# A language-model tower on one core: the v product of batch 2 in the place of unused products, and group copies ahead of the exps

## The chip, the core and the metric

The kernel runs on one core of a Trainium2 chip. The core has engines that run side by side, each through its own queue of instructions: TensorE (PE in the profile, PEld for its loads of the stationary operand), VectorE (DVE), ScalarE (ACT), GpSimd (POOL) and SyncE (SP, which here only issues DMAs). They wait for one another by semaphores. The metric is the device time of one execution in microseconds (us), the median of several runs; lower is better.

## What is computed

The reference, cut to its core (8 sequences of 256 tokens, width 256, 16 heads of 16, 8 experts):

```python
h = embeddings[x]                                  # one-hot product in the reference
y = layernorm(h)
q, k, v = split(y @ w_qkv)                         # 16 heads of 16
q = q * cos + rotate_half(q) * sin                 # the same for k
attn = softmax(einsum("bhqd,bhkd->bhqk", q, k) * 16 ** -0.5)
h = h + merge(einsum("bhqk,bhkd->bhqd", attn, v)) @ w_proj
z = layernorm(h)
chosen = argmax(einsum("bsh,eh->bse", z, gate_w))
out = h + z + expert_w[chosen] @ z                 # per token
```

## The kernel before

Every engine has a program of its own, written out in Python, and the programs meet at semaphores. A batch is one sequence: 256 tokens as two tiles of 128. To keep float32 accuracy at the speed of the rounded type, operands are split into a high and a low part, and a product is three matmuls (high by high, high by low, low by high) for each of two halves of the contraction (`product`, L488).

All engines run through the same steps b = 0, 1, ..., each of 16 slots s. In step b several batches are in flight: the exps and outputs of batch b, the raw scores of batch b + 1 (for their row maxima), the projections of batches ahead, the output projection, norm and gate of batch b - 1, and the experts of batch b - 2. Tables (FRONT, EARLY, TWO, FOUR, POST, LAST) say for each stage in which slot, relative to its batch, it is issued; batch 2 goes by TWO. What precedes step 0 is listed by hand at the end of each engine's program, down to the unused products.

PE's part. In each even slot `visit(b, s // 2)` multiplies one pair of heads: per half two matmuls of scores with the maximum already taken off (into t_pair, L640), which the exps of ACT read, and two of raw scores of the next batch (into s_pair, L599), which DVE reduces to row maxima (L1030). A visit waits for the exps and maxima of the visit before. `outputs(b, g)` (L676, slots 5, 9, 13 and slot 1 of the next step) multiplies four heads' exps by v into o_bank, columns 0 to 255. `max_transpose` (L620) turns the maxima of eight heads into columns 256 to 511 of the same bank; for u = 0 it comes in slot 10 of steps 0 and 1 and in slot 11 later, and it waits (o_ok) until ACT has copied group 1 of the step's outputs. `project_qk` and `project_v` are the products with w_qkv. `x_transpose` (L506), `on_transpose` (L698) and `y_transpose` (L714) turn the normed x, the normed outputs and the second norm. `fill(o, n)` (L494) multiplies weights by weights n times into a bank that nobody reads afterwards: products whose result is unused. In step 0 one to four of them follow every visit.

ACT's part. In each even slot `exp(b, v)` does the two exps of a visit (L894). All its other work is the helper `copy` (L843): `values` puts v where the outputs read it, `outputs(b, g)` moves a group from o_bank to o_t, `max_row` moves the turned maxima (SP sends them on by DMA to the operands of the next exps), `o_high`, `x_high` and `y_high` make high parts; DVE makes the low parts from them (`x_low` L1001, `o_low` L1053). Each engine takes its instructions strictly in the order written.

DVE splits the maxima into high and low parts (`max_split`, L1037 a CAST and L1039 a subtraction) and norms x (`f_norm_b`, L995, writes xn). POOL adds the two halves of the rotation (L406), computes the low parts of the expert weights (L429) and the reciprocal standard deviations (L388, L414).

Before the change, v of batch 2 is projected in slot 7 of step 0 into f_bank, after the low parts of k are done (qkl_ok); `values(2)` copies it in the same slot.

Of the kernel before, what the change touches and what calls it, by code (L numbers as in the profile page):

```python
# [36 lines left out]
def tower(nc, x, emb, w_qkv, w_proj, gate_w, expert_w, rope, ramp, out):  # L37
# [12 lines left out]
    with ExitStack() as ctx:  # L50
# [84 lines left out]
        f_bank = bank("f_bank")  # L135
        o_bank = bank("o_bank")
        m_bank = bank("m_bank")
        e_bank = bank("e_bank")
# [10 lines left out]
        xt_ps, xh_ok, xl_ok, v_ps, v_ok, qk_ps = map(sem, "xt_ps xh_ok xl_ok v_ps v_ok qk_ps".split())  # L149
# [26 lines left out]

        FRONT = dict(stats=-8, norm=-6, x=-5, x_low=-4, qk0=-3, qk1=-1, rotate0=-2, rotate1=0, t0=1, low0=2, t1=3, low1=4, v=5)
        EARLY = dict(stats=-12, norm=-9, x=-7, x_low=-6, qk0=-5, qk1=-4, rotate0=-3, rotate1=-2, t0=0, low0=1, t1=2, low1=3, v=5)
        TWO = dict(rotate0=0, rotate1=1, t0=2, low0=3, t1=4, low1=5, v=7)
        FOUR = dict(FRONT, stats=-10, norm=-8, x=-7, x_low=-6, qk0=-5, rotate0=-3, qk1=-2, v=-3)  # L180
        POST = dict(o0=2, o1=4, norm0=3, norm1=5, on=6, o_low=7, proj=8, residual=9, stats=10, g_norm=11,
                    y=12, y_low=13, gate=14, gate_t=15, choose=15)
# [6 lines left out]
        def front(k, what):  # L189
            table = {2: TWO, 3: EARLY, 4: FOUR}.get(k, FRONT)  # L190
            return SLOTS * (k - 2) + table[what] if k > 1 and what in table else None
# [8 lines left out]
        def here(b, k):  # L200

            return 0 <= b + k < NB
# [12 lines left out]
            return m_bank if k in (1, 2) else f_bank  # L215

        def v_bank(k):
            return o_bank if k < 2 else e_bank if k == 4 else f_bank

        def x_parts(k):  # L220
            return (y_h[0], y_l[0]) if k == 1 else (x_h, x_l)
# [258 lines left out]
        def _(pe):  # L480
# [10 lines left out]
            def fill(o, n):  # L491

                for i in range(n):
                    mm(o[:, :], wqkv_h[:, 0, 0:P], wqkv_h[:, 0, 0:512], start=True, stop=True)  # L494
# [14 lines left out]
            def project_v(b, tiles=range(NT)):  # L509
                if tiles[0] > 0:  # L510
                    pass
                elif b == 4:
                    wait(pe, xl_ok, b + 1)
                    wait(pe, on_ok, NT)
                elif b >= 2:
                    wait(pe, qkl_ok, (b - 1) * NT + NT)
                elif b == 1:
                    wait(pe, v_ok, b)
                else:
                    pe.wait_ge(z_in, z_copied(1, 3))  # L520
                x_h, x_l = x_parts(b)
                for t in tiles:
                    m = product(v_bank(b)[:, t * D:(t + 1) * D], lambda c: x_h[:, c, t, :], lambda c: x_l[:, c, t, :],
                                lambda c: wqkv_h[:, c, 2 * D:3 * D], lambda c: wqkv_l[:, c, 2 * D:3 * D])
                if tiles[-1] == NT - 1:
                    m.then_inc(v_ps, 1)
# [86 lines left out]
            def max_transpose(b, u):  # L613

                wait(pe, o_ok, (b - 1) * GROUPS + (4 if u else 2))
                if b == 0:
                    pe.wait_ge(v_ok, 2)
                wait(pe, ml_ok, b * 2 + u + 1)
                for t in range(NT):
                    m = tr(o_bank[0:16, N + t * P:N + (t + 1) * P].bitcast(F32R),  # L620
                           max_parts[:, u, t, :, :, :].rearrange("p i a j -> p (i a j)"), ident_r[:, :])
                m.then_inc(mt_ps, 1)
# [126 lines left out]
            def step(b, p):  # L749
                for s in range(SLOTS):  # L750
                    g_at = SLOTS * b + s
                    if s % 2 == 0:
                        visit(b, s // 2)
                        if b == 0:
                            fill(m_bank, 3 if s == 0 else 4 if s == 2 else 1)
                    if here(b, 0) and s == 3:
                        max_transpose(b, 1)
                    if here(b, 1) and s == maxima_slot(b + 1):
                        max_transpose(b + 1, 0)
                    for k in batches(post, "o1", g_at):  # L760
                        if not last(k):
                            o_transpose(k, 1)
                    for k in batches(post, "on", g_at):
                        on_transpose(k)
                    for k in batches(post, "proj", g_at):
                        if last(k):
                            out_project(k)
                    for k in batches(post, "y", g_at):
                        y_transpose(k)
                    for k in batches(post, "gate", g_at):  # L770
                        gate(k, k % 2)
                    for k in batches(post, "gate_t", g_at):
                        gate_transpose(k)
                    for k in batches(front, "x", g_at):
                        x_transpose(k)
                    for t in range(NT):
                        for k in batches(front, f"qk{t}", g_at):
                            project_qk(k, t)
                    for t in range(NT):
                        for k in batches(front, f"t{t}", g_at):  # L780
                            qk_transpose(k, t)
                    for k in batches(front, "v", g_at):
                        project_v(k)
                    if here(b, -1) and s == 1:
                        outputs(b - 1, 3)
                    if here(b, 0) and s in (5, 9, 13):
                        outputs(b, (s - 5) // 4)
                    if here(b, -2) and unit_in(b, s) is not None:
                        experts(b - 2, p, unit_in(b, s), expert_banks(b - 2))
                    for k in batches(post, "o0", g_at):  # L790
                        o_transpose(k, 0)
                        if last(k):
                            o_transpose(k, 1)
                    for k in batches(post, "proj", g_at):
                        if not last(k):
                            out_project(k)
# [36 lines left out]
            fill(m_bank, 1)  # L833
            visit(-1, 7)
            project_qk(2, 1, [1])
            fill(m_bank, 2)
            steps(step)


        @block.scalar  # L840
        def _(act):
# [8 lines left out]
            def values(b):  # L850
                wait(act, v_ps, b + 1)
                copy(vals[b % VALS][:, :, :, 0:HD], v_bank(b)[:, :].rearrange("p (t h d) -> p t h d", t=NT, h=NH)).then_inc(v_ok, 1)
# [36 lines left out]
            def exp(b, v):  # L889
                if v % 2 == 0:  # L890
                    wait(act, o_ps, b * GROUPS + v // 2 - 1)
                for half in range(2):
                    wait(act, t_ps, b * NH + 2 * v + half + 1)
                    nc.scalar.activation(probs[:, (2 * v + half) % RING, :, :].rearrange("p c n -> p (c n)"), t_pair[:, half, :],  # L894
                                         ACT.Exp, scale=SCALE).then_inc(exp_ok, 1)

            def outputs(b, g):
                wait(act, o_ps, b * GROUPS + g + 1)
                if g == 0:
                    wait(act, ot_ps, b * NT)  # L900
                copy(o_t[:, g, :], o_bank[:, 0:N]).then_inc(o_ok, 1)
# [20 lines left out]
            def step(b, p):  # L922
                for s in range(SLOTS):
                    g_at = SLOTS * b + s
                    if here(b, 0) and s % 2 == 0:
                        exp(b, s // 2)
                    if here(b, 0) and s == 3:
                        max_row(b, 1)
                    if here(b, -1) and s == 1:
                        outputs(b - 1, 3)  # L930
                    for k in batches(front, "x", g_at):
                        x_high(k)
                    if here(b, 0) and s in (6, 10, 14):
                        outputs(b, (s - 6) // 4)
                    for k in batches(post, "on", g_at):
                        o_high(k)
                    for t in range(NT):
                        for k in batches(front, f"t{t}", g_at):
                            qk_high(k, t)
                        for k in batches(front, f"low{t}", g_at):  # L940
                            qk_high_again(k, t)
                    for k in batches(front, "v", g_at):
                        values(k)
                    if here(b, 1) and s == maxima_slot(b + 1):
                        max_row(b + 1, 0)
                    for k in batches(post, "y", g_at):
                        y_high(k, k % 2)
                    for k in batches(post, "gate", g_at):
                        gate_row(k)
                    if b < 2 and s % 4 == 1:  # L950
                        expert_weights(4 * b + s // 4)
# [309 lines left out]
```

## Time and profile before

| what | us |
|---|---|
| median of 3 runs (303.13 to 305.42) | 303.5 |
| the profiled execution, by the same clock | 303.43 |
| its span, first to last instruction | 301.6 |
| PE busy | 278.1 |
| DVE busy | 242.2 |
| ACT busy | 132.5 |

A profile holds one execution. Times within it are counted from the start of its span. Its rows say how long an instruction or a run of alike ones took, and in brackets how long the engine had been idle and whom it waited for. Matmuls are pipelined: one is listed with 0.28 or 0.39 us, but the next begins 0.12 or 0.23 us after it. A line number can be that of a helper (L488, L843), so the tile's name says which use it is.

### The profile page before, as it was taken

The numbers are of one execution on the slowest core, as the hardware profiler recorded it, in microseconds if no ns is written. First come the engines' busy times: TensorE is split into PE (matmuls) and PEld (weight loads), VectorE is DVE, ScalarE is ACT, GpSimd is POOL, SyncE is SP. The second block draws the span as 40 slices with busy tenths as digits, with TensorE's granted clock in tenths as the row PEclk, the third lists the DMA queues.
The fourth block names the chain that finished last, engine by engine and source line by source line (L and its number), as shares of the span: only waits on it lengthen the run. The fifth ranks groups of instructions, "written<-read, shape, count | busy, mean of one in ns | idle before, by whom it ended". The sixth has DMA issues, their size and how long they took to land.

```text
span 301.6 us, 5654 instructions
## 1 busy us (share of the span) xinstructions
PE 278.1 (92%) x2068; PEld 199.2 (66%) x2068; DVE 242.2 (80%) x602; ACT 132.5 (44%) x271; POOL 88.7 (29%) x105
## 2 busy tenths in 40 slices
PE   2798999898898999999999999999999999999895
PEld 2577666555576676777667776777667666667584
DVE  8698899698879898879978798869888965557765
ACT  3165438667465442553336443643433455330100
POOL 5735628184334042502240132202200300210400
PEclk9999999999999999999999999999999999999999
DMA  4440625905800840176003900193010010010011
GB/s 120 147 190 8 168 51 95 132 8 98 120 1 13 147 65 2 43 120 95 4 2 90 149 12 2 37 158 54 5 36 2 2 37 3 3 35 0 0 37 35
DMA packets 10803, 17.55 MB, mean 58 GB/s; under 512 B 2024, under 2 KB 4883, under 8 KB 10648
## 3 DMA queue, kind: packets, MB, share of 16 engines
q1 hardware_dynamic: 9988, 16.62, 27.5%
q0 software_dynamic: 768, 0.55, 0.8%
q8 instruction: 17, 0.28, 0.5%
q14 instruction: 10, 0.08, 0.1%
q10 hardware_dynamic: 20, 0.02, 0.0%
HBM read 5.30 MB, written 2.10 MB: 25 GB/s over the span
## 4 chain that ended last, share of the span: by engine, by line
PE 63%; DVE 25%; ACT 5%; issue 4%; POOL 2%; DVEq 0%; POOLq 0%
PE e_bank L488 19%; PE f_bank L488 10%; PE o_bank L676 9%; DVE neg_max L1030 6%; PE t_pair L640 5%; DVE acc L1128 4%; PE s_pair L488 4%; PE m_bank L488 3%; PE s_pair L599 2%; PE m_bank L690 2%; PE m_bank L722 2%; ACT probs L894 1%; POOL h L376 1%; PE m_bank L698 1%; ACT parts L843 1%
## 5 line engine op out<-in xcount | busy, mean ns | idle before, releaser
L894 ACT ACTIVATE probs<-t_pair 128x512 f32<-128x512 f32 x128 | 69.5, 595 | 85.9 <-PE t_pair L640 85.5
L1030 DVE TENSOR_REDUCE neg_max<-s_pair 128x2 f32<-128x512 f32 x120 | 76.9, 683 | 9.7 <-PE s_pair L599 9.5
L640 PE MATMUL t_pair<-stacks 50*128 50x256 f32 x256 | 46.8, 308 | 1.6 <-DVE neg_max L1030 0.8
L640 PEld LDWEIGHTS t_pair<-stacks 50*128 50x128 f32 x256 | 32.8, 185 | 23.4 <-issue 21.5
L599 PE MATMUL s_pair<-stacks 48*128 48x256 f32 x240 | 44.8, 309 | 0.2 <-ACT stacks L843 0.2
L488 PE MATMUL e_bank<-ew_h,y_h 128*128 128x512 f32 x92 | 40.2, 437 | 1.9 <-DVE acc L1128 1.5
L1128 DVE SCALAR_TENSOR_TENSOR acc<-e_bank,mask,acc 128x256 f32<-128x256 f32 x66 | 28.9, 479 | 11.6 <-PE e_bank L488 11.5
L488 PE MATMUL e_bank<-ew_l,y_h 128*128 128x512 f32 x92 | 36.3, 395 | 0.0
L488 PE MATMUL e_bank<-ew_h,y_l 128*128 128x512 f32 x92 | 36.2, 393 | 0.0
L406 POOL TENSOR_TENSOR qk<-rope_a,rope_b 128x512 f32<-128x512 f32 x16 | 20.8, 1300 | 48.3 <-DVE rope_b L1017 48.3
L676 PE MATMUL o_bank<-probs,vals 128*32 128x256 f32 x512 | 34.3, 385 | 0.0
L599 PEld LDWEIGHTS s_pair<-stacks 48*128 48x128 f32 x240 | 31.3, 185 | 0.9 <-issue 0.4
L488 PEld LDWEIGHTS e_bank<-ew_h,y_h 128*128 128x128 f32 x92 | 17.3, 188 | 9.0 <-DVE acc L1128 3.9
L412 POOL TENSOR_SCALAR g_ve<-g_mv 128x2 f32<-128x2 f32 x8 | 2.0, 246 | 68.9 <-DVE g_mv L986 68.9
L676 PEld LDWEIGHTS o_bank<-probs,vals 128*32 128x32 f32 x512 | 13.4, 109 | 12.4 <-issue 5.4
L488 PEld LDWEIGHTS e_bank<-ew_l,y_h 128*128 128x128 f32 x92 | 17.3, 188 | 4.0
L376 POOL DMA_INDIRECT h<-in_emb,ids x16 | 17.8, 1110 | 5.6 <-issue 3.1
L843 ACT ACTIVATE o_t<-o_bank 128x256 f32<-128x256 f32 x32 | 12.5, 390 | 14.7 <-PE o_bank L676 14.7
L488 PEld LDWEIGHTS e_bank<-ew_h,y_l 128*128 128x128 f32 x92 | 17.4, 189 | 2.1
L488 PE MATMUL f_bank<-wqkv_h,x_h 128*128 128x512 f32 (+1 forms) x42 | 15.1, 360 | 0.6 <-DVE x_l L1001 0.4
L423 POOL TENSOR_TENSOR res<-acc 128x256 f32<-128x256 f32 x14 | 10.3, 735 | 16.4 <-DVE acc L1128 16.4
L488 PE MATMUL f_bank<-wqkv_h,x_l 128*128 128x512 f32 (+1 forms) x42 | 14.3, 341 | 0.0
(182 smaller groups left out, 554.5 us busy)
## 6 DMA issues: line engine op xcount, KB each, us to landing
stacks<-parts SPq DMA_DIRECT2D x36, 256.0 KB, 6.8
ew_raw<-in_expert_w SPq DMA_DIRECT2D x1, 2048.0 KB, 8.4
out<-res SPq DMA_DIRECT2D x7, 256.0 KB
stacks<-parts SPq DMA_DIRECT2D x12, 128.0 KB, 3.3
probs<-in_w_qkv SPq DMA_DIRECT2D x2, 384.0 KB, 3.1
stacks<-max_rows SPq DMA_DIRECT2D x30, 8.0 KB
h<-in_emb,ids POOLq DMA_INDIRECT x16, 7.3
probs<-in_w_proj SPq DMA_DIRECT2D x1, 256.0 KB
```

What stands on the lines that cost most here:

```text
L376: g.indirect_dma_start(h0[:, j, :], None, emb, bass.IndirectOffsetOnAxis(ap=ids[:, j:j + 1], axis=0), bounds_check=V - 1, oob_is_err=False ...
L406: g.tensor_tensor(turned, rope_a[:, t, :, :].rearrange("p (g j) d -> p g j d", j=j), rope_b[:, t, :, :].rearrange("p (g j) d -> p g j d", ...
L423: g.tensor_tensor(res[:, t, :], acc[:, 0, t, :], acc[:, 1, t, :], ALU.add).then_inc(res_ok, 1)
L488: m = mm(o, a(c), w(c), start=(c == 0 and n == 0), stop=(c == C - 1 and n == 2))
L599: m = mm(scores_pair(b, v)[:, half, t * N:(t + 1) * N], stacks[b % STACKS][r:r + KS, pair, 0, t * P:(t + 1) * P], stacks[b % STACKS][r:r + ...
L640: m = mm(t_pair[:, half, c * N:(c + 1) * N], stacks[b % STACKS][r:r + KM, pair, 1, c * P:(c + 1) * P], stacks[b % STACKS][r:r + KM, pair, ...
L676: m = mm(o_bank[STRIP * j:STRIP * (j + 1), 0:N], vals_flat[b % VALS][:, at:at + STRIP], probs[:, (4 * g + j) % RING, c, :], start=(c == 0) ...
L690: m = tr(strips_bank(b, t)[:, g * P:(g + 1) * P], o_t[:, g, t * P:(t + 1) * P], ident[:, :])
L843: return nc.scalar.activation(o, i, ACT.Copy)
L894: nc.scalar.activation(probs[:, (2 * v + half) % RING, :, :].rearrange("p c n -> p (c n)"), t_pair[:, half, :], ACT.Exp, scale=SCALE).then ...
L1030: v.tensor_reduce(neg_max[:, k // 4, :, 4 * half + k % 4], scores_pair(b, k)[:, half, :].rearrange("p (t n) -> p t n", t=NT), AX.X, ALU.ma ...
L1128: v.scalar_tensor_tensor(out=acc[:, j, t, :], in0=y, scalar=mask[:, p, t, e:e + 1], in1=base[:, t, :] if u == 0 else acc[:, j, t, :], op0= ...
```

## The change

The v product of batch 2 goes to o_bank. Its first half (token tile 0) stands in place of the two unused products ahead of step 0, its second half behind visit 0 in place of three. Three unused products stay behind visit 1 (before: four); those behind the later visits of step 0 are gone. The entry v=7 of the table TWO goes, and with it the product and the copy of slot 7. ACT's `values(2)` follows the exps of visit 0, and the waits are changed to suit (the product waits until v of batch 1 is copied from o_bank, and the transposes of the maxima until v of batch 2 is). On ACT, in every step, `outputs` of slots 6, 10 and 14 stands ahead of that slot's `exp`.

```diff
-        TWO = dict(rotate0=0, rotate1=1, t0=2, low0=3, t1=4, low1=5, v=7)
+        TWO = dict(rotate0=0, rotate1=1, t0=2, low0=3, t1=4, low1=5)
...
         def v_bank(k):
-            return o_bank if k < 2 else e_bank if k == 4 else f_bank
+            return o_bank if k < 3 else e_bank if k == 4 else f_bank
...
-                elif b >= 2:
+                elif b >= 3:
                     wait(pe, qkl_ok, (b - 1) * NT + NT)
-                elif b == 1:
+                elif b >= 1:
                     wait(pe, v_ok, b)
...
                 if b == 0:
-                    pe.wait_ge(v_ok, 2)
+                    pe.wait_ge(v_ok, 3)
...
                     if s % 2 == 0:
                         visit(b, s // 2)
-                        if b == 0:
-                            fill(m_bank, 3 if s == 0 else 4 if s == 2 else 1)
+                        if b == 0 and s == 0:
+                            project_v(2, [1])
+                        if b == 0 and s == 2:
+                            fill(m_bank, 3)
...
             project_qk(2, 1, [1])
-            fill(m_bank, 2)
+            project_v(2, [0])
             steps(step)
...
+                    if here(b, 0) and s in (6, 10, 14):
+                        outputs(b, (s - 6) // 4)
                     if here(b, 0) and s % 2 == 0:
                         exp(b, s // 2)
+                    if b == 0 and s == 0:
+                        values(2)
...
-                    if here(b, 0) and s in (6, 10, 14):
-                        outputs(b, (s - 6) // 4)
```

On PE, between the last product of q and k for batch 2 and visit 0 of step 0 (o_bank rows are half of v, m_bank rows unused products):

```order
 L488 MATMUL e_bank<-wqkv_h,x_l 128x512
 L488 MATMUL e_bank<-wqkv_l,x_h 128x512
-L494 MATMUL m_bank<-wqkv_h 128x512 x2
+L488 MATMUL o_bank<-wqkv_h,x_h 128x256
+L488 MATMUL o_bank<-wqkv_h,x_l 128x256
+L488 MATMUL o_bank<-wqkv_l,x_h 128x256
+L488 MATMUL o_bank<-wqkv_h,x_h 128x256
+L488 MATMUL o_bank<-wqkv_h,x_l 128x256
+L488 MATMUL o_bank<-wqkv_l,x_h 128x256
```

Six matmuls of 256 columns stand where two of 512 stood; the other six follow visit 0 in the same way.

On ACT, slots 9 to 14 of step 0, before (o_t is the copy of a group's outputs, probs are the exps of a visit, max_rows the turned maxima):

```order
L843 ACTIVATE x_h<-f_bank 128x512
L843 ACTIVATE ew_h<-ew_raw 128x512
L894 ACTIVATE probs<-t_pair 128x512 x2
L843 ACTIVATE o_t<-o_bank 128x256
L843 ACTIVATE max_rows<-o_bank 16x256
```

And the same slots now:

```order
L845 ACTIVATE x_h<-f_bank 128x512
L845 ACTIVATE ew_h<-ew_raw 128x512
L845 ACTIVATE o_t<-o_bank 128x256
L896 ACTIVATE probs<-t_pair 128x512 x2
L845 ACTIVATE max_rows<-o_bank 16x256
```

The copy of group 1, for which the transposes of the maxima wait, has changed places with the two exps of visit 5.

## Rows read from the trace of the kernel before

**Rows 1.** The page, part 1: busy us, share of the span, instructions.

```profile
PE 278.1 (92%) x2068; PEld 199.2 (66%) x2068; DVE 242.2 (80%) x602; ACT 132.5 (44%) x271; POOL 88.7 (29%) x105
```

**Rows 2.** The page, part 4: the chain that ended last, by engine.

```profile
PE 63%; DVE 25%; ACT 5%; issue 4%; POOL 2%; DVEq 0%; POOLq 0%
```

**Rows 3.** The waits, whole run: us in total, times, longest us.

```profile
PE o_bank L620 <- ACT o_t L843: 2.0, 2, 1.2
...
PEld t_pair L640 <- ACT probs L894: 0.9, 2, 0.6
```

**Rows 4.** PE in order of time, step 0: start us, us, instruction [idle before].

```profile
40.77 0.35 PE L640 MATMUL t_pair<-stacks 50*128 50x256 f32 x1 [0.32 <-DVE neg_max L1030]
...
43.80 1.20 PE L494 MATMUL m_bank<-wqkv_h 128*128 128x512 f32 x4
...
49.76 0.28 PE L488 MATMUL f_bank<-wqkv_h,x_h 128*128 128x256 f32 x1
...
52.89 0.63 PE L506 MATMUL f_bank<-ident,xn 128*128 128x128 f32 x4 [0.43 <-DVE xn L995]
53.45 1.07 PE L676 MATMUL o_bank<-probs,vals 128*32 128x256 f32 x16
...
55.12 0.50 PE L494 MATMUL m_bank<-wqkv_h 128*128 128x512 f32 x1
56.40 0.29 PE L620 MATMUL o_bank<-ident_r,max_parts 128*16 128x128 f32 x2 [0.78 <-ACT o_t L843]
...
63.06 0.35 PE L640 MATMUL t_pair<-stacks 50*128 50x256 f32 x1 [0.33 <-DVE neg_max L1030]
```

**Rows 5.** DVE in order of time, step 0 and the start of step 1.

```profile
46.10 0.69 DVE L1022 TENSOR_TENSOR parts<-f_bank,parts 128x512 fp32r<-128x512 f32 x1 [0.49 <-ACT parts L843]
...
50.67 1.21 DVE L1037 CAST max_parts<-neg_max 128x16 fp32r<-128x16 f32 x1
...
58.64 1.29 DVE L1030 TENSOR_REDUCE neg_max<-s_pair 128x2 f32<-128x512 f32 x2 [2.33 <-PE s_pair L599]
...
63.79 1.21 DVE L1039 TENSOR_TENSOR max_parts<-neg_max,max_parts 128x16 fp32r<-128x16 f32 x1
```

**Rows 6.** POOL in order of time, the same stretch.

```profile
50.57 1.28 POOL L429 TENSOR_TENSOR ew_l<-ew_raw,ew_h 128x512 fp32r<-128x512 f32 x1
...
63.67 1.30 POOL L406 TENSOR_TENSOR qk<-rope_a,rope_b 128x512 f32<-128x512 f32 x1
```

**Rows 7.** ACT in order of time, slot 10 of step 0.

```profile
54.98 1.08 ACT L894 ACTIVATE probs<-t_pair 128x512 f32<-128x512 f32 x2 [0.32 <-PE t_pair L640]
55.95 0.39 ACT L843 ACTIVATE o_t<-o_bank 128x256 f32<-128x256 f32 x1
```

**Rows 8.** Step 1 in order of time, from PE's, DVE's and POOL's lists.

```profile
75.67 0.39 PE L488 MATMUL m_bank<-wp_h,o_h 128*128 128x256 f32 x1 [0.66 <-DVE o_l L1053]
...
79.06 0.66 DVE L1001 TENSOR_TENSOR x_l<-f_bank,x_h 128x512 fp32r<-128x512 f32 x1
...
80.55 0.71 POOL L414 TENSOR_TENSOR g_rs<-g_ve,neg_half 128x2 f32<-128x2 f32 x1
...
80.67 0.29 PE L620 MATMUL o_bank<-ident_r,max_parts 128*16 128x128 f32 x2 [1.21 <-ACT o_t L843]
...
83.01 0.66 PE L714 MATMUL m_bank<-ident,yn 128*128 128x128 f32 x4
```

**Rows 9.** Step 7 in order of time, from ACT's and PE's lists.

```profile
254.23 0.62 ACT L843 ACTIVATE o_h<-m_bank 128x512 fp32r<-128x512 f32 x1
...
255.63 0.38 PE L488 MATMUL m_bank<-wp_h,o_h 128*128 128x256 f32 x1 [0.25 <-DVE o_l L1053]
```

**Rows 10.** Windows: stretch us, length, PEclk, DMA share, GB/s.

```profile
61.50:62.00 0.50, 1.00 0.00 0
```

**Rows 11.** PE in order of time, the start of the program.

```profile
5.32 4.67 PE L494 MATMUL s_pair<-wqkv_h 128*128 128x512 f32 x13 [5.32 <-ACT wqkv_h L843]
...
11.24 0.66 PE L506 MATMUL f_bank<-ident,xn 128*128 128x128 f32 x4 [1.25 <-DVE xn L995]
```

## The prediction, before the result was known

> **What bounds the kernel now.** I read the page first: TensorE (PE) is busy 92% of a span of 301.6 us [rows 1], and the chain of waits is made of 63% PE and 25% VectorE (DVE) with 5% ScalarE (ACT) [rows 2]. So a microsecond is won only where PE stands still or does work that nobody reads, and only if DVE does not come last there instead. The list of waits names one place that the change touches: PE stands 2.0 us in two waits at the transposes of the maxima (L620) for ACT's copy of a group's outputs (o_t), and its weight loads wait only 0.9 us for exps in the whole run [rows 3]. Then I read step 0 in order of time on PE, DVE, GpSimd (POOL) and ACT [rows 4 to 7], step 1 in the same way [rows 8], and the one wait of step 7 that looks alike [rows 9].
>
> **The v product in place of fills.** One unused product costs 0.23 us: four of them take 1.20 us, the last one 0.50 of it, so (1.20 - 0.50)/3 [rows 4]. One of the twelve matmuls of v costs 0.12 (the twelve fill the slot from 49.76 to about 51.2 [rows 4]), so a half of v (six) is 0.72 us.
> - Ahead of visit 0: 0.72 in place of two fills, 0.46. The visit waits 0.32 there for DVE's maxima [rows 4], which hides the 0.26 more. Cost 0; 0.26 if that cover were gone.
> - Behind visit 0: 0.72 in place of three fills, 0.69. Cost 0.03, and the next visit also waits for a maximum.
> - ACT's copy of v (128x512, so about as long as an exp, of which two take 1.08 [rows 7]) now stands between the exps of visits 0 and 1, and can push those of visit 1 by 0.3. The fills and transposes that PE still runs between visits 1 and 2, over 1.2 us [rows 4], cover that. Cost 0; 0.3 without the cover.
> - Behind visit 1: three fills for four, gain 0.23. This one is on the chain: the transposes behind it feed ACT's copy of parts, and DVE sits idle 0.49 for that copy at 46.10 [rows 5]. DVE then runs without a gap to 50.67, so its chain moves by 0.23.
> - Six single fills (six slots) and the v product in slot 7: 6 x 0.23 + 1.45 = 2.8 us of PE time, which looks like the large term. I put nearly all of it at nothing. Behind slot 7 the transposes of x for batch 3 wait 0.43 for DVE's xn [rows 4], and xn stands behind the split of the maxima, whose CAST of 16 columns took 1.21 us at 50.67 and ended with POOL's TENSOR_TENSOR of 50.57 to 51.85 [rows 5, 6]. POOL's chain is its own (gathers, expert weights) and doesn't move. With DVE 0.23 earlier the CAST slips in before POOL, but the subtraction behind it doesn't, and is held just so, as at 63.79, where it took 1.21 beside POOL's 63.67 to 64.97 [rows 5, 6]. So xn comes 0.2 earlier and no more; PE, without v and fills, stands still some 1.6 us instead.
>
> That hold is the one price to be bounded from both sides. If POOL held DVE as long as before: 0. If it held nothing: 1.3 (xn could start right behind the split, near 50.7 in place of 52.0). I take 0.2, since two rows show the hold. The Trainium skill (SBUF — State Buffer, Who interferes with whom) says that a VectorE instruction with two SBUF inputs and a GpSimd instruction that reads SBUF exclude one another for a whole instruction, and that the first to start wins. The two rows agree with it; without that rule the term would be up to 1.3 in place of 0.2.
>
> **The copies ahead of the exps.** In slots 6, 10 and 14 ACT now copies a group first. The group's eight matmuls are issued on PE ahead of that slot's visit: begun at 53.45 they take 1.07, and the exps of the visit start at 54.98 [rows 4, 7]. That leaves 0.46 us for a copy of 0.39 [rows 7], so exps are not pushed.
> - Step 0, slot 10: before, PE ended visit 5 and its fill, and stood to 56.40 for a copy that began at 55.95, behind both exps [rows 4, 7]. Now the copy is done near 54.9, so the transposes start where the fill stood, 55.12, less the 0.2 of above: 1.28 earlier, of which I take off 0.13, since after a stall the product behind them follows at once and without one it waits for them. Term: 1.15. With the 0.2 visit 6 comes 1.36 earlier. DVE had waited 2.33 for that visit [rows 5] and then runs on to the maxima that release step 1's first visit (63.06, idle 0.33 for them [rows 4]), so the 1.36 goes through, and the last fills hide in PE's new gap there. The rows of the maxima also have to land: DMA traffic ends before 61.50 [rows 10], ahead of 63.06 - 1.36 = 61.70. This caps the gain of step 0 near 1.6 to 1.8.
> - Step 1, slot 6: ACT's copy o_h, behind the exps, begins up to 0.3 sooner; PE idles 0.66 for o_l behind it [rows 8]. Between 0 and 0.3; I take 0.19.
> - Step 1, slot 10: PE idles 1.21 at 80.67 [rows 8]. Without it two others come last. The product behind it needs x_l, 79.06 + 0.66 - 0.19 = 79.53. And the transposes of y at 83.01 need yn, which waits for POOL's rstd: 80.55 + 0.71 - 0.19 = 81.07, then 0.74 for yn and some wait, 81.9. So step 1 ends 83.01 - 81.9 = 1.11 earlier (the 0.19 is in it).
> - Steps 2 to 6: no wait of PE for a copy is left there, 0. Step 7: PE idles 0.25 for o_l of batch 6 at 255.63, behind an o_h copy at 254.23 that begins earlier by a copy's time [rows 9]: 0.25.
>
> **Sum.** 1.36 + 1.11 + 0.25 = 2.72 us off the profiled execution's 303.43 us (span 301.6 and 1.8 around it): 300.7. The median of the runs shown, 303.5, lies 0.07 above that execution: 300.8.
>
> **Rivals.**
> 1. *Less comes through (301.2 to 302.6, say 302.0).* The stall goes, but what comes next is as late: x_l and rstd in step 1, ACT's queue in step 0. With 0.75 + 0.75 for the two stalls and nothing else it is 1.5. For it: both followers are 0.3 or less behind. Against: each was worked out above from rows.
> 2. *DVE is not held in step 0 (300.2).* Then the cap is the landing of the maxima, taken in the middle of the last half microsecond with traffic, 61.25: 1.8 + 1.11 + 0.25 = 3.2. For it: DVE is within 0.2 us of passing POOL. Against: it has three instructions to get past.
> 3. *The clock falls: the side of slower.* Place: step 0 from 46 to 53 us, where fills and v go and PE will be idle 1.6 us in one piece. At the start of the program, after 5.3 us of idleness, 13 fills took 4.67 us [rows 11] where 13 x 0.23 and an end make 3.2: the first ran near half speed, 1.5 us lost. At worst PE runs at half speed from the transposes of x at 52.89 to step 1 at 63.06 [rows 4], and all of these 10.2 us double. So 1.5 to 10.2 us are lost; I take 4 (nearer to the start of the program, the only row that shows it), which gives 304.8, and it is slower than before from 2.7 us on. Against: PE idled 1.25 us at 11.24 [rows 11], and the fills and products behind it ran at full speed; the page grants the full clock in every slice (in the first ones too, so its clock row alone proves little). The Trainium skill (TensorE: Matmul & The Clock Gate, What's actually happening) says that the throttled 1.2 GHz is the default and activity lifts it to 2.4 GHz; by that the dropped fills are at risk, and the time would be the 304.8 of this rival.
> 4. *A copy holds back exps (302).* The spare time is 0.46 against 0.39. If copies came late by 0.39 in all 24 places, 9.4 us of exp time would move, but PE waits so seldom for exps (0.9 us [rows 3]) that about 1 is likely lost.
>
> **How the numbers follow.** Forecast 0.55 (300.3 to 301.2), rival 1 0.15, rival 2 0.16, rival 3 0.08, rival 4 0.06. One per cent, about what a measurement of this kernel can tell from no change, is 3.0 us, so the line lies at 300.5, close to the forecast. Faster by more: a third of the forecast (0.18) and nearly all of rival 2 (0.15), 0.33. Slower by more than 306.5: half of rival 3 and a bit of rival 4, 0.05. The rest, 0.62, lies within. The range 299.9 to 302.2 leaves out most of rival 3, part of 1 and 4, and the lowest end of 2.
>
> **What would show it.** Right: both waits of L620 for o_t gone; the split of the maxima at 50.4 with a subtraction of over 1 us; PE idle 1 to 2 us before the transposes of x for batch 3; the first visit of step 1 near 61.7, the transposes of y in step 1 near 80.5 (81.9 less 1.36); PE's idle at o_l in step 7 gone; matmuls of 512 columns at 0.23 us throughout. Wrong: a granted clock under 1.00 or doubled matmuls in step 0, new waits of t_pair's loads for exps, or xn of batch 3 well before 51.8.

## The result, and the profile after

The changed kernel takes 302.39 us (median of 9 runs, 301.86 to 304.19) against 303.5: a ratio of 0.9951 with a 95% interval of 0.9928 to 0.9975. It is faster, by 0.5%, which is less than the 1% that the prediction set as the line; the forecast was 300.8 and its range ended at 302.2, so the median lies 0.2 us outside (the ratio, taken of 303.5, makes 302.0, just inside). The profiled execution took 302.15 us, with a span of 300.3.

The page after, part 1 and the clock row of part 2 (tenths of full speed, 40 slices of 7.5 us):

```profile
PE 277.4 (92%) x2056; PEld 198.7 (66%) x2056; DVE 241.9 (81%) x602; ACT 134.5 (45%) x271; POOL 88.5 (29%) x105
...
PEclk9999999799999999999999999999999999999999
```

PE has 12 matmuls fewer than in [rows 1], all of them unused products of 0.23 us, 2.8 us of work, and yet is busy only 0.7 us less. Most of the difference lies in the eighth slice, where the granted clock fell to 0.7. The mean granted clock of the whole run was 0.994. It was under 1 (0.983 to 0.994) in all nine runs, and in five of them 0.987 or less, so the half clock lasted longer in these than in the profiled one.

PE in order of time, step 0 (start us, us, instruction, idle before):

```profile
41.09 0.35 PE L640 MATMUL t_pair<-stacks 50*128 50x256 f32 x1
...
50.40 0.35 PE L640 MATMUL t_pair<-stacks 50*128 50x256 f32 x1 [0.83 <-ACT probs L896]
...
52.98 1.09 PE L506 MATMUL f_bank<-ident,xn 128*128 128x128 f32 x4 [1.59 <-DVE xn L999]
...
54.00 1.93 PE L676 MATMUL o_bank<-probs,vals 128*32 128x256 f32 x16
...
56.55 0.29 PE L620 MATMUL o_bank<-ident_r,max_parts 128*16 128x128 f32 x2
...
63.21 0.35 PE L640 MATMUL t_pair<-stacks 50*128 50x256 f32 x1 [0.98 <-DVE neg_max L1034]
```

The wait of L620 for o_t is gone, as forecast, and PE stands still 1.59 us ahead of the transposes of x. But these four transposes now take 1.09 where they took 0.63, and the sixteen matmuls of the outputs 1.93 where they took 1.07 [rows 4]. The windows of the same stretch (us, length, busy us and count of PE, PEld, DVE, ACT, POOL, then the granted clock, DMA share, GB/s) show it beside the clock:

```profile
51.00:52.00 1.00, 0.39 (x4) 0.18 (x4) 1.00 (x1) 1.00 (x2) 1.00 (x1) 1.00 1.06 164
52.00:53.00 1.00, 0.02 (x1) 0.05 (x1) 1.00 (x4) 0.05 (x1) 0.15 (x1) 0.76 1.14 131
53.00:54.00 1.00, 1.00 (x5) 0.67 (x5) 1.00 (x2) 0.00 (x0) 0.00 (x0) 0.50 1.00 168
54.00:55.00 1.00, 1.00 (x13) 0.54 (x16) 0.30 (x2) 0.89 (x2) 0.00 (x0) 0.50 1.10 127
55.00:56.00 1.00, 1.00 (x14) 0.19 (x8) 0.43 (x1) 0.22 (x1) 0.70 (x1) 0.53 1.03 164
56.00:57.00 1.00, 1.00 (x12) 0.83 (x13) 0.55 (x1) 0.97 (x3) 0.58 (x1) 1.00 1.05 131
```

From about 52.5 to 55.9 the granted clock is 0.50, that is 1.2 of 2.4 GHz, and PE works through all but the first half microsecond of it. It shows in one slice out of forty. In the profile before, the clock was full there.

DVE and POOL in order of time, the same place:

```profile
50.75 0.19 DVE L1041 CAST max_parts<-neg_max 128x16 fp32r<-128x16 f32 x1
50.98 1.21 DVE L1043 TENSOR_TENSOR max_parts<-neg_max,max_parts 128x16 fp32r<-128x16 f32 x1
52.11 0.73 DVE L999 TENSOR_SCALAR xn<-h,f_mv,f_rs 128x256 f32<-128x256 f32 x2
```

```profile
50.89 1.26 POOL L429 TENSOR_TENSOR ew_l<-ew_raw,ew_h 128x512 fp32r<-128x512 f32 x1
```

The CAST slips in ahead of POOL's TENSOR_TENSOR (0.19 in place of 1.21 [rows 5]), and the subtraction behind it is held (1.21).

PE in steps 1 and 7:

```profile
75.61 0.39 PE L488 MATMUL m_bank<-wp_h,o_h 128*128 128x256 f32 x1 [0.44 <-DVE o_l L1057]
...
79.33 0.29 PE L620 MATMUL o_bank<-ident_r,max_parts 128*16 128x128 f32 x2
...
82.05 0.66 PE L714 MATMUL m_bank<-ident,yn 128*128 128x128 f32 x4
...
254.35 0.39 PE L488 MATMUL m_bank<-wp_h,o_h 128*128 128x256 f32 x1
```

No wait of L620 is left in step 1 either, and the wait for o_l of batch 6 in step 7 [rows 9] is gone.

Set against the first visits of steps 0 and 1, the gain splits so. Step 0 took 63.06 - 40.77 = 22.29 us [rows 4] and takes 63.21 - 41.09 = 22.12: 0.17 gained where 1.36 was forecast. Step 1 up to the transposes of y took 83.01 - 63.06 = 19.95 [rows 4, 8] and takes 82.05 - 63.21 = 18.84: 1.11, as forecast. In step 7 the wait of 0.25 is gone, as forecast. The profiled execution reached step 0 0.32 late, ahead of anything that the change touches there; 0.17 + 1.11 + 0.25 - 0.32 is 1.21 of the 1.28 us between the two profiled executions.

### The profile page after: what moved, and what is told of

It reads as the page before. It is cut to its first block, busy times and chain, and to the rows that moved or that the text cites. A ratio compares the mean times of both kernels' runs of the same rounds, so it can differ in the third digit from the quotient of the medians.

```text
span 300.3 us, 5630 instructions
## 1 busy us (share of the span) xinstructions
PE 277.4 (92%) x2056; PEld 198.7 (66%) x2056; DVE 241.9 (81%) x602; ACT 134.5 (45%) x271; POOL 88.5 (29%) x105
## 4 chain that ended last, share of the span: by engine, by line
PE 66%; DVE 24%; ACT 4%; issue 3%; DMA 1%; POOL 0%; SPq 0%; DVEq 0%
PE e_bank L488 19%; PE f_bank L488 10%; PE o_bank L676 9%; DVE neg_max L1034 6%; PE t_pair L640 6%; DVE acc L1132 4%; PE s_pair L488 4%; PE s_pair L494 2%; PE m_bank L488 2%; PE s_pair L599 2%; PE m_bank L690 2%; PE m_bank L722 2%; PE m_bank L698 1%; PE o_bank L488 1%; ACT parts L845 1%
## 5 line engine op out<-in xcount | busy, mean ns | idle before, releaser
L676 PE MATMUL o_bank<-probs,vals 128*32 128x256 f32 x512 | 35.1, 393 | 0.0
L494 PE MATMUL s_pair<-wqkv_h 128*128 128x512 f32 x26 | 9.5, 520 | 5.9 <-ACT wqkv_h L845 5.9
L488 PE MATMUL f_bank<-wqkv_h,x_h 128*128 128x512 f32 (+1 forms) x38 | 14.1, 370 | 0.7 <-DVE x_l L1005 0.6
```

The costliest lines, as they stand in the source:

```text
L488: m = mm(o, a(c), w(c), start=(c == 0 and n == 0), stop=(c == C - 1 and n == 2))
L676: m = mm(o_bank[STRIP * j:STRIP * (j + 1), 0:N], vals_flat[b % VALS][:, at:at + STRIP], probs[:, (4 * g + j) % RING, c, :], start=(c == 0) ...
```

## The experiments

The theory: the copies ahead of the exps bring the gain, and the half clock of step 0, brought on by the products taken out of it, eats about half. The rivals: the copies are worth less than priced; DVE behind POOL is what delays step 0; the one long idle stretch of PE (1.59 us) is what costs the clock. "Clock kept" below counts the executions with a mean granted clock of 0.998 or more; each ratio is against the kernel before on the same chip, and not all kernels ran on the same one. Unused products are no part of what is computed, so every kernel here computes the whole reference.

| kernel | us | ratio (95%) | clock kept |
|---|---|---|---|
| after | 302.39 | 0.9951 (0.9928 to 0.9975) | 0 of 9 |
| after with nine unused products put in | 300.54 | 0.9914 (0.9877 to 0.9952) | 7 of 9 |
| before with the copies moved, nothing else | 301.1 | 0.9912 (0.9882 to 0.9942) | 6 of 6 |
| after with the copies behind the exps again | 306.42 | 1.0094 (1.0059 to 1.0129) | 0 of 6 |
| after with POOL's product later | 301.12 | 0.9912 (0.9881 to 0.9942) | 2 of 9 |
| after with six products behind visit 4 | 302.44 | 0.9945 (0.9924 to 0.9966) | 2 of 12 |
| after with the single products kept | 302.34 | 0.9952 (0.9913 to 0.999) | 4 of 12 |
| copies moved, single products dropped, v in slot 7 | 300.7 | 0.9916 (0.9889 to 0.9942) | 8 of 9 |
| POOL later and five products put in | 299.94 | 0.9882 (0.986 to 0.9904) | 4 of 6 |

**Unused products put back into the gaps.**

```diff
-                        if b == 0 and s == 2:
-                            fill(m_bank, 3)
+                        if b == 0 and s in (2, 6, 8):
+                            fill(m_bank, {2: 3, 6: 3, 8: 6}[s])
```

> The changed kernel with nine unused products put back in step 0: three behind visit 3 and six behind visit 4, where PE stood still. Theory (the lost clock ate the gain of step 0): the products fill PE's idle time, the granted clock is 1.000 throughout, matmuls of 512 columns keep their 0.23 us, and from the first visit of step 0 to the first of step 1 it takes 20.9 to 21.2 us in place of the changed kernel's 22.1; the run is 1.1 to 1.3 us faster than the changed kernel, 300.9 to 301.3. Rival (the transposes of the maxima wait for something else, and PE's speed does not matter there): the stretch stays at 22.1 or grows by what the nine products cost, and the run takes 302.4 or more.

Measured: 300.54 us. PE of this kernel, step 0:

```profile
50.72 1.65 PE L494 MATMUL m_bank<-wqkv_h 128*128 128x512 f32 x6
...
52.39 0.63 PE L506 MATMUL f_bank<-ident,xn 128*128 128x128 f32 x4
52.95 1.07 PE L676 MATMUL o_bank<-probs,vals 128*32 128x256 f32 x16
...
54.62 0.29 PE L620 MATMUL o_bank<-ident_r,max_parts 128*16 128x128 f32 x2
...
61.29 0.35 PE L640 MATMUL t_pair<-stacks 50*128 50x256 f32 x1 [0.98 <-ACT probs L896]
```

The transposes of x start as long after the first visit as without these products (52.39 - 40.51 = 11.88, and 52.98 - 41.09 = 11.89), so more work on PE costs nothing. They then take 0.63 and not 1.09, and L620 comes 14.11 us after the first visit in place of 15.46: 1.35 us earlier by the clock alone. Step 0 takes 61.29 - 40.51 = 20.78, a gain of 1.51. Against its chip's 303.3, the time is 2.76 lower; the sum in the prediction was 2.72. So the sum as a whole held at full clock, and the clock took the rest. The time is below the 300.9 to 301.3 that were expected, and two of the nine executions lost the clock all the same.

**The copies alone, on the kernel before.**

```diff
+                    if here(b, 0) and s in (6, 10, 14):
+                        outputs(b, (s - 6) // 4)
                     if here(b, 0) and s % 2 == 0:
                         exp(b, s // 2)
...
-                    if here(b, 0) and s in (6, 10, 14):
-                        outputs(b, (s - 6) // 4)
```

> The kernel before with only ScalarE's copies of groups ahead of the exps; v of batch 2 and all unused products as they were. Theory (the copies bring everything, moving v and dropping products brings 0.2 and costs the clock): clock 1.000, both waits of the transposes of the maxima for o_t gone, step 0 shorter by 0.9, step 1 by 1.1, step 7 by 0.25, together 2.2: 301.1 to 301.4, faster than the changed kernel. Rival (the freed PE time in step 0 is what made the changed kernel faster): 303.2 to 303.5, as before.

Measured: 301.1 us, full clock in all six runs. PE of this kernel, step 0:

```profile
52.59 0.63 PE L506 MATMUL f_bank<-ident,xn 128*128 128x128 f32 x4 [0.43 <-DVE xn L995]
...
54.82 0.50 PE L494 MATMUL m_bank<-wqkv_h 128*128 128x512 f32 x1
55.16 0.29 PE L620 MATMUL o_bank<-ident_r,max_parts 128*16 128x128 f32 x2
...
61.84 0.35 PE L640 MATMUL t_pair<-stacks 50*128 50x256 f32 x1 [0.33 <-DVE neg_max L1030]
```

L620 waits for nothing. Step 0 takes 61.84 - 40.46 = 21.38, a gain of 0.91. Two moved lines on ACT bring 2.2 us, more than the whole change does. What is missing to 1.51 stands in the rows. L620 comes 55.16 - 40.46 = 14.70 after the first visit, 0.59 later than with the nine products (14.11). Of that, 0.25 is the later xn (52.59 - 40.46 = 12.13 against 11.88), and 0.34 the single product behind visit 5, which is on the chain once the stall is gone (54.82 to 55.16). The one behind visit 6 is not: from L620 to the first visit of step 1 it takes 6.68 us with it and 6.67 without.

**The v product and the dropped products alone.**

```diff
-                    if here(b, 0) and s in (6, 10, 14):
-                        outputs(b, (s - 6) // 4)
                     if here(b, 0) and s % 2 == 0:
                         exp(b, s // 2)
...
+                    if here(b, 0) and s in (6, 10, 14):
+                        outputs(b, (s - 6) // 4)
```

> The changed kernel with ScalarE's copies of groups back behind the exps: only v moved and products dropped. Theory: the clock still falls to half for 3 us or more from about 52.5 us, the wait of the transposes of the maxima for o_t comes back in steps 0 and 1, and the run is slower than before by about 1: 304.2 to 304.8. Rival (dropping the products is worth something by itself): 302.5 to 303.3.

Measured: 306.42 us, slower than before, and by more than expected. PE of this kernel, steps 0 and 1:

```profile
52.55 1.08 PE L506 MATMUL f_bank<-ident,xn 128*128 128x128 f32 x4 [1.60 <-DVE xn L999]
53.57 1.94 PE L676 MATMUL o_bank<-probs,vals 128*32 128x256 f32 x16
...
57.39 0.29 PE L620 MATMUL o_bank<-ident_r,max_parts 128*16 128x128 f32 x2 [1.21 <-ACT o_t L845]
...
65.68 1.94 PE L676 MATMUL o_bank<-probs,vals 128*32 128x256 f32 x16
...
82.55 0.29 PE L620 MATMUL o_bank<-ident_r,max_parts 128*16 128x128 f32 x2 [1.21 <-ACT o_t L845]
```

Both waits are back, at 1.21 us each. And the clock fell a second time, at the outputs of 65.68 (1.94 again). The direction was as expected; the size was not. The expectation counted one fall. The profiled execution had two and took 305.32; the others had a mean clock of 0.978 to 0.989 and took 306.03 to 308.10.

**POOL's product later.** POOL waits for the norm of x of batch 3 before it makes the second low part of the expert weights.

```diff
                     if s == 1 and here(b, 4):
                         gather(b + 4)
+                    if b == 0 and s == 5:
+                        pool.wait_ge(f_normed, 4 * NT)
                     if s % 4 == 1 and b < 2:
                         expert_weights([4 * b + s // 4])
```

> The changed kernel with one wait more: GpSimd's low part of the second group of expert weights is held until the normed x of batch 3 is written, so it cannot stand beside VectorE's split of the maxima in step 0. Theory (GpSimd's TENSOR_TENSOR holds VectorE's subtraction): the subtraction takes 0.17 in place of 1.21 us, xn comes 1.0 us earlier, PE's idle time before the transposes of x falls from 1.6 to under 0.7, the clock stays at 1.000, and step 0 takes 20.1 to 20.9 us (22.1 in the changed kernel), bounded by the landing of the maxima; 300.0 to 300.9. Rival (the subtraction is slow for another reason): it still takes 1.2 us, the clock falls as before, 302.4.

Measured: 301.12 us. DVE, POOL and PE of this kernel in order of time:

```profile
50.42 0.18 DVE L1043 CAST max_parts<-neg_max 128x16 fp32r<-128x16 f32 x1
50.63 0.18 DVE L1045 TENSOR_TENSOR max_parts<-neg_max,max_parts 128x16 fp32r<-128x16 f32 x1
50.72 0.73 DVE L1001 TENSOR_SCALAR xn<-h,f_mv,f_rs 128x256 f32<-128x256 f32 x2
```

```profile
51.53 1.27 POOL L429 TENSOR_TENSOR ew_l<-ew_raw,ew_h 128x512 fp32r<-128x512 f32 x1 [0.97 <-DVE xn L1001]
```

```profile
50.06 0.35 PE L642 MATMUL t_pair<-stacks 50*128 50x256 f32 x1 [0.82 <-ACT probs L898]
...
51.60 0.91 PE L508 MATMUL f_bank<-ident,xn 128*128 128x128 f32 x4 [0.54 <-DVE xn L1001]
...
52.44 1.94 PE L678 MATMUL o_bank<-probs,vals 128*32 128x256 f32 x16
```

The hold is real: with POOL out of the way the subtraction takes 0.18 in place of 1.21, and xn starts about 1.0 earlier after the first visit. But the expectation missed on the clock. PE's idle time ahead of the transposes is only 0.54 us, and the clock still fell (1.94 for the outputs). In the two executions that kept it the kernel took 299.56 and 299.81; those with a clock of 0.992 to 0.994 took 301.0 to 301.5, and one with 0.983 took 303.15. So a mean clock of 0.992 to 0.994 goes with a loss of some 1.5 us, and an idle stretch of 1.59 us is not needed for the fall.

**Only the long gap filled.** Six unused products behind visit 4, none behind visit 3.

```diff
-                        if b == 0 and s == 2:
-                            fill(m_bank, 3)
+                        if b == 0 and s in (2, 8):
+                            fill(m_bank, {2: 3, 8: 6}[s])
```

> The changed kernel with only the six products behind visit 4 put back, which fill the one long idle piece ahead of the transposes of x; the shorter idle pieces behind visits 2 and 3 stay. If the one long piece lost the clock: clock 1.000, step 0 20.8 us, 300.4 to 300.9. If PE's lighter load from visit 2 on counts as well: the clock still falls in most executions, 301.3 to 302.4.

Measured: 302.44 us; the clock was kept in 2 of 12 executions. Windows of the profiled one (columns as above):

```profile
49.00:50.00 1.00, 0.27 (x4) 0.07 (x2) 1.00 (x3) 1.00 (x4) 0.92 (x3) 1.00 0.72 156
50.00:51.00 1.00, 0.91 (x8) 0.65 (x8) 0.93 (x3) 0.82 (x2) 1.00 (x2) 0.97 1.10 250
51.00:52.00 1.00, 1.00 (x4) 0.83 (x3) 1.00 (x2) 0.75 (x2) 0.86 (x1) 0.50 1.07 164
```

The clock fell near 50.9, just as the six products began, behind a microsecond (49 to 50) in which PE worked only 0.27. That is the stretch between visits 3 and 4, from which the v product was taken. The kernel with nine products differs from this one only by three more in that stretch, and in its row for the same microsecond PE is busy 1.00 in place of 0.27, the other engines as before:

```profile
49.00:50.00 1.00, 1.00 (x5) 0.60 (x7) 1.00 (x2) 1.00 (x3) 0.92 (x3) 1.00 0.91 230
```

It lost the clock in 2 of 9 executions, this one in 10 of 12. The two ran on different chips; but no other pair changes so little.

**The single products kept, v moved.**

```diff
-                        if b == 0 and s == 2:
-                            fill(m_bank, 3)
+                        if b == 0 and s > 0:
+                            fill(m_bank, 3 if s == 2 else 1)
```

> The changed kernel with the single unused products behind visits 2 to 7 of step 0 put back, as they were before; only v stays moved. If dropping the singles lost the clock: clock 1.000, 300.4 to 300.9. If taking the v product out of slot 7 lost it (1.4 us of work in one piece): the clock falls as in the changed kernel, 301.8 to 302.6.

Measured: 302.34 us, the clock kept in 4 of 12 executions. These four took 300.68 to 301.08. In the profiled execution the clock stayed at half much longer. Windows:

```profile
50.00:52.00 2.00, 1.42 (x9) 0.84 (x9) 1.93 (x4) 1.58 (x4) 1.86 (x2) 0.92 1.11 207
52.00:54.00 2.00, 1.31 (x8) 0.92 (x12) 1.74 (x4) 0.18 (x1) 0.00 (x0) 0.50 1.05 144
...
60.00:62.00 2.00, 2.00 (x10) 1.42 (x10) 0.81 (x2) 0.78 (x2) 0.00 (x0) 0.52 0.02 6
62.00:64.00 2.00, 2.00 (x19) 1.27 (x21) 2.00 (x4) 0.82 (x2) 0.24 (x1) 1.00 0.00 0
```

**v left in slot 7, the single products dropped, the copies moved** (against the kernel before):

```diff
-                        if b == 0:
-                            fill(m_bank, 3 if s == 0 else 4 if s == 2 else 1)
+                        if b == 0 and s in (0, 2):
+                            fill(m_bank, 3 if s == 0 else 4)
...
+                    if here(b, 0) and s in (6, 10, 14):
+                        outputs(b, (s - 6) // 4)
                     if here(b, 0) and s % 2 == 0:
                         exp(b, s // 2)
...
-                    if here(b, 0) and s in (6, 10, 14):
-                        outputs(b, (s - 6) // 4)
```

> The kernel before with the copies ahead of the exps and the six single unused products of step 0 dropped; v of batch 2 stays in slot 7. If dropping the singles lost the clock: it falls in step 0, 301.8 to 302.6. If taking v out of slot 7 lost it: clock 1.000 and 300.7 to 301.2, as the same kernel with its products.

Measured: 300.7 us, the clock kept in 8 of 9 executions. PE of this kernel, step 0:

```profile
52.67 0.63 PE L506 MATMUL f_bank<-ident,xn 128*128 128x128 f32 x4 [1.03 <-DVE xn L995]
...
54.91 0.29 PE L620 MATMUL o_bank<-ident_r,max_parts 128*16 128x128 f32 x2
...
61.58 0.35 PE L640 MATMUL t_pair<-stacks 50*128 50x256 f32 x1 [0.98 <-DVE neg_max L1030]
```

PE idles 1.03 in one piece, longer than the 0.54 and 0.82 of the kernel with POOL's product later, and the transposes run at full speed (0.63). Step 0 takes 20.93, a gain of 1.36. With the copies moved in all four, this closes a square: the clock was lost in 0 of 6 executions with v in slot 7 and the single products kept, in 1 of 9 with v in slot 7 and these dropped, in 8 of 12 with v moved and these kept, and in 9 of 9 with v moved and these dropped. The second and the third of these ran on one chip. The corners are not quite alike otherwise: where v is moved it also takes the place of five unused products, and one fewer stands behind visit 1. Still, the kernel that kept the single products and moved v lost the clock far oftener than the one that dropped them and left v. So it is above all the v product that kept the clock where it stood. With the clock kept, moving it brings little: 20.93 against 20.78 in step 0.

PE's busy time around slot 7, changed kernel first, then this one (windows):

```profile
48.00:50.00 2.00, 1.17 (x12) 0.65 (x8) 2.00 (x4) 1.97 (x5) 1.97 (x3) 1.00 0.31 73
```

```profile
48.00:50.00 2.00, 1.75 (x14) 1.40 (x15) 2.00 (x5) 1.97 (x6) 1.89 (x4) 1.00 0.42 95
```

**Both mends together**: POOL's product later, as above, and five products in the gaps.

```diff
-                        if b == 0 and s == 2:
-                            fill(m_bank, 3)
+                        if b == 0 and s in (2, 6, 8):
+                            fill(m_bank, {2: 3, 6: 3, 8: 2}[s])
```

> The changed kernel with GpSimd's low part of the second group of expert weights held until xn of batch 3 is written, and five unused products put back in step 0: three behind visit 3 and two behind visit 4. Theory (two separate losses, the held subtraction and the clock): the subtraction takes 0.17 us, the clock stays at 1.000, step 0 takes 19.8 to 20.2 us, and the run is 0.6 to 1.2 faster than with nine products alone: 299.3 to 299.9. Rival (something else bounds step 0 by then, the landing of the maxima above all): step 0 stays near 20.8, 300.3 to 300.6.

Measured: 299.94 us, 1.2% under the kernel before and the best of all. PE of this kernel, step 0:

```profile
51.49 0.63 PE L508 MATMUL f_bank<-ident,xn 128*128 128x128 f32 x4
52.04 1.07 PE L678 MATMUL o_bank<-probs,vals 128*32 128x256 f32 x16
...
60.98 0.35 PE L642 MATMUL t_pair<-stacks 50*128 50x256 f32 x1 [1.59 <-DMA stacks<-max_rows]
```

Step 0 takes 60.98 - 40.62 = 20.36, a gain of 1.93, where 19.8 to 20.2 us were expected. The first visit of step 1 now waits 1.59 us for the DMA that lands the maxima, which the prediction named as the cap of step 0 (near 1.6 to 1.8; it came out a little higher). The clock was lost in 2 of 6 executions even so.

## Why the prediction was right or wrong

- *The v product around visit 0*: right. It costs nothing there: the first visit starts 1.18 us behind the start of the last product of q and k in both profiles. With one unused product fewer behind visit 1, xn comes about 0.2 earlier after the first visit, as priced.
- *DVE held beside POOL*: right in both parts, the CAST ahead of POOL and the subtraction held. The run with POOL later shows that POOL is the cause. The Trainium skill (SBUF — State Buffer, Who interferes with whom) says of a VectorE instruction with two SBUF inputs beside a GpSimd read that one blocks the other, and that the order of issue decides which; 1.21 beside POOL and 0.18 without it agree. Of the two rows that the prediction gave for this, only the subtraction has two inputs; the CAST, with one, was held as long [rows 5]. Rival 2 did not happen. (Its time should read 303.5 - 3.2 = 300.3.)
- *The copies ahead of the exps*: right but for a small term. Both waits went, step 1 gave 1.11 to the hundredth, and the wait of 0.25 in step 7 is gone. With the clock kept, step 0 gave 1.51 where 1.36 was forecast. The sum took off 0.13 there, for a product that would wait for the transposes once the stall was gone; it did not come. From L620 to the first visit of step 1 it is 6.66 us before and after and 6.67 with nine products, so step 0 ends as much earlier as L620 starts. The measured time lies in the range of rival 1, but not by its mechanism: every term came through, and the clock took it back. Of rival 4 there is a wait of 0.83 for exps at 50.40, ahead of the longer one for xn, so it costs nothing.
- *"PE, without v and fills, stands still some 1.6 us instead"*, and the 2.8 us of products at nothing: this is the step that failed. PE stood still 1.59 us, but the lighter work of this stretch was not free. It cost the clock, and the half clock cost 1.35 us of the 1.51 in the profiled execution.
- *Rival 3* is what happened: the clock fell in all nine runs, in the profiled one at the place named. It had a chance of 0.08. Its size was off the other way: 4 us were taken and the low end was 1.5, but the profiled fall cost 1.35, so the kernel was not slower. The argument against it (PE idled 1.25 us at 11.24 and then ran at full speed [rows 11]) was one row, from a stretch with heavy work around it. A single idle stretch says little: 1.03 kept the clock in one kernel, and idle stretches of 0.82 and 0.54 lost it in another.

The Trainium skill (TensorE: Matmul & The Clock Gate, What's actually happening) says that half rate is the default and activity releases it. The runs agree in that the clock fell where PE had less to do and came back under steady work; in one execution some 8 us of it passed before it did.

What stays open is what exactly decides. In the changed kernel PE is busy 0.93 of the 2 us from 62 to 64 as well, with the clock full:

```profile
62.00:64.00 2.00, 0.93 (x10) 0.57 (x10) 1.93 (x5) 1.32 (x4) 2.00 (x3) 1.00 0.00 0
```

In the kernel with six products and in that without the copies, PE is busy 0.99 and 1.08 us of the same stretch, and the clock fell again behind it, at about 64.6 and 65.7. That the clock is lost oftener when the stretch behind visit 3 is thinned is shown by the square and by the pair of six and nine products; why a given execution keeps it is not.

## What to carry to other kernels

Work that nobody reads may be there for the clock. Before it is dropped, or before real work is moved out of a thin stretch, price the stretch at half speed too, and read the granted clock of several runs rather than of one profile. And do the part that takes a wait away first, by itself: here two moved lines brought more than the whole change.

## What the runs showed of the hardware that was not expected

- Whether the clock falls differs between executions of one kernel: kept in 4 of 12 with the single products, in 2 of 9 with POOL's product later. The kernel before loses it too: 4 of 17 executions on one chip had a mean granted clock of 0.994 and took 305.05 to 305.32 us in place of 303.18 to 303.95, and 3 of 26 on another had 0.983 to 0.994. So the change made a loss the rule that had been the exception.
- In the changed kernel the clock was back at 55.9, 3.4 us after it fell. In the profiled execution with the single products it stayed at half from about 51.7 to 61.9, although PE was busy without a break from 54 on.
